# Wider value products, full-height cross-attention queries, another issuing queue for the query spread and a pipelined drain in a fused attention, Mamba and cross-attention kernel

## The chip, the cores and the metric

The kernel runs on one core of one Trainium2 chip. The metric is the device time of one execution in microseconds, the median of several runs. One further execution was recorded by the hardware profiler; all rows below come from it.

## What is computed

32 sequences of 128 tokens with 256 features go through two layers, all in float32.

- Layer 0: attention with 16 heads of 16 features (query from x, key and value from the context), in which the scores are scaled by a distance effect worked out from a first softmax and its running sum, and a second softmax follows; then an output projection, a layer norm, a feed-forward block of 1024 and a second layer norm.
- Layer 1: a Mamba-2 block (normalisation, one wide input projection, a causal convolution of 4 taps, a scan over the tokens, gating, output projection), then cross attention with 8 heads of 32 features to the context, and a residual sum.

```python
scores = jnp.einsum('bqhd,bkhd->bhqk', q, k) * np.float32(1.0 / np.sqrt(dh))
scores = jnp.where(pad_mask[:, None, None, :], jnp.float32(-1000000000.0), scores)
p = jax.nn.softmax(scores, axis=-1)
ctx = jnp.einsum('bhqk,bkhd->bqhd', p, v).reshape(b, Lq, D)
return resid + ctx @ Wo
```

## The kernel before, in words

Sequences are worked on in 16 pairs (PAIR = 2, NP = 16). Every engine runs its own program, written out by hand and tied to the others by semaphores, and nothing is reordered at run time but weight loads. `run` (after line 300) is a software pipeline: an iteration has 64 slots, a pair takes four iterations (LAGS = 3), and in each slot the engine goes through the pairs in flight, the oldest first. The table `AT` says at which slot of its pair's life each step is put in its engine's program; slot 129 is slot 1 of the pair's third iteration. The slots set only the order within each engine; what time a step starts at comes from its waits. Iterations 0 to 3 are written out, 4 to 15 are a hardware loop, and 16 to 18 drain: in iteration 16 pair 15 ends its attention and feed-forward block while pair 14 is in Mamba, 17 holds the Mamba block of pair 15 and the cross attention of pair 14, and 18 only the cross attention of pair 15.

PSUM has eight banks with fixed owners: `scores` (2), `turned`, `attn_out`, `ffn`, `mamba` (2) and `cross`.

- The attention runs in 8 units a pair (4 heads each, one every 6 slots). TensorE adds a causal mask (line 1092, bf16) and scores 4 heads (line 1096) against `q0m`, in which all rows but those of one head are zero, so that all 128 rows take part. `q0m` is filled by four DMAs from `q0` (line 537), issued by ScalarE right after it has evicted the query (line 532). After the two softmaxes the weights are turned (line 1058), exponentiated (line 568) and multiplied with the values (line 1115): for each head its 128x128 weights are loaded and only the 17 columns of that head's `v0` are streamed (16 features and a column of ones, which gives the sum).
- A float32 product is issued as two instructions with a weight load each, so a group of four heads shows as 8 matmuls.
- Between the feed-forward block and Mamba the chain is: sum and moments, centring, scale and shift on GpSimd, squares on ScalarE (line 595), scaling (line 875), a turn on TensorE (`t_xn`, line 1051), its eviction by ScalarE (`xnT`, line 601), and the input projection (`xbc0`, line 1025).
- The cross attention (`cross_`) owns one bank, so its steps are in a row: k and v projections, the turned centred input, the query projection, then 4 units (4 heads each, one every 9 slots): pad mask (line 1236), scores (line 1065), maximum (line 965), shift (line 684), turn (line 1058), exponential (line 690), values (line 1249, 33 columns a head), reciprocal and product (lines 973 and 975). The next unit's mask waits for `co_ready` of the one before. The scores use only 64 of the 128 rows: `q1` holds the query twice, masked by the parity of the head, and `score` takes the half `r0:r0+64`. The eviction of the query (line 698) is four passes of 128x256, that of the centred input (line 693) one of 128x512.
- SyncE issues loads and stores in a fixed order: for each iteration i the wait for `v_proj` of pair i-1, the loads of xT and cT for pair i, then cTc for pair i-2, x for pair i and the store of pair i-3.

The eviction that feeds the spread reads in full:

```python
last.then_inc(q_ready.sem, 1)
act.wait_ge(q_ready.sem, q_ready.at(p, 1))
for j in range(4):
    act.dma_start(q0m[32 * j:32 * (j + 1), :, 2 * j:2 * j + 2, :],
                  q0[32 * j:32 * (j + 1), :, :, :]).then_inc(q_spread.sem, 16)
```

## Time and profile before

| what | value |
|---|---|
| median of 3 runs | 1583.86 us (1583.35 to 1585.25) |
| the profiled execution | 1590.81 us, span of its trace 1589.0 us |
| mean granted clock of TensorE | 0.902 of full speed |
| TensorE matmuls busy | 1416.8 us (89%) |
| TensorE weight loads busy | 1224.8 us (77%) |
| VectorE busy | 1170.2 us (74%) |
| ScalarE busy | 1057.4 us (67%) |
| GpSimd busy | 635.1 us (40%) |
| DMA traffic | 53.99 MB, mean 34 GB/s |

The engines work side by side, so the shares don't add up. TensorE works at one of two clock levels, 1.2 or 2.4 GHz; a granted clock of 0.5 means the lower one and 1.0 the higher, and a value between is the mean of a stretch. Matmuls overlap their neighbours, so what a matmul costs in a stream is the distance from the start of its group to the start of the next one and not its own duration. In the view of busy time by stage the columns are the stretch, its length, busy time of PE (matmuls), PEld (weight loads), DVE (VectorE), ACT (ScalarE) and POOL (GpSimd), each with its number of instructions, then the granted clock, the DMA share and GB/s. In a timeline they are the start, the length, the engine with its line, and in brackets the idle time before it with what ended it.

### The profile page before, as it was taken

To read this page: it belongs to the slowest core of one execution; us is meant where nothing else is said; L and a number is where in the kernel's file an instruction comes from. 1 tells how busy PE (TensorE), PEld (TensorE's weight loads), DVE (VectorE), ACT (ScalarE), POOL (GpSimd) and SP (SyncE) were. 2 spreads that over 40 slices of the span, in tenths; PEclk is the share of its full clock that TensorE was granted. 3 is DMA by queue.
4 is the path that set the end of the run, shared out by engine and by line. 5 is a ranking of instruction groups with operands and counts; after the bars stand their busy time and mean duration, and the time that the engine had idled before them with its cause. 6 is when DMAs were issued, how large, how long until landed. Compare 5 with 4: busy or idle time off the path is not lost.

```text
span 1589.0 us, 26010 instructions
## 1 busy us (share of the span) xinstructions
PE 1416.8 (89%) x8392; PEld 1224.8 (77%) x8392; DVE 1170.2 (74%) x2161; ACT 1057.4 (67%) x2549; POOL 635.1 (40%) x514
## 2 busy tenths in 40 slices
PE   3667799999999999999999999999999999998776
PEld 2667687887878797888879797888879797877564
DVE  2847786959697886969597886959697887955531
ACT  2546657767686867768686867768686767763621
POOL 3446352535345352535345352535345352621000
PEclk8569889999999999999999999999999999999975
DMA  6001101110101000110101101110101101000000
GB/s 215 14 20 31 50 1 27 48 28 28 47 27 41 32 20 26 46 26 27 46 27 37 36 20 26 45 28 27 46 27 33 40 20 26 33 7 34 33 8 7
DMA packets 33065, 53.99 MB, mean 34 GB/s; under 512 B 5249, under 2 KB 23169, under 8 KB 30721
## 3 DMA queue, kind: packets, MB, share of 16 engines
q1 hardware_dynamic: 25216, 28.19, 5.6%
q10 hardware_dynamic: 7808, 25.30, 5.2%
q8 instruction: 21, 0.34, 0.1%
q14 instruction: 20, 0.16, 0.0%
HBM read 40.76 MB, written 4.33 MB: 28 GB/s over the span
## 4 chain that ended last, share of the span: by engine, by line
PE 62%; DVE 15%; ACT 10%; issue 7%; ACTq 3%; POOL 1%; DMA 1%; SPq 0%; DVEq 0%; POOLq 0%
PE mamba L1025 13%; PE ffn L1145 7%; PE ffn L1025 7%; PE scores L1096 5%; PE cross L1025 4%; PE attn_out L1115 4%; PE cross L1065 3%; PE mamba L1191 3%; PE turned L1058 3%; PE cross L1249 3%; ACTq L537 2%; DVE e L812 2%; ACT q L532 2%; PE cross L1058 2%; DVE xh L785 2%
## 5 line engine op out<-in xcount | busy, mean ns | idle before, releaser
L454 POOL TENSOR_TENSOR dec<-e,distg 128x512 f32<-128x512 f32 x128 | 166.9, 1304 | 444.1 <-DVE e L812 286.9
L443 POOL TENSOR_TENSOR dec<-dec,m 128x512 f32<-128x512 f32 x128 | 142.3, 1112 | 110.3 <-DVE m L827 110.3
L457 POOL TENSOR_TENSOR dec<-dec,rz 128x512 f32<-128x512 f32 x128 | 161.2, 1259 | 47.9 <-DVE rz L817 40.4
L899 DVE SCALAR_TENSOR_TENSOR acc<-mamba,convw,acc 128x254 f32<-128x254 f32 (+2 forms) x288 | 115.4, 469 | 87.5 <-ACT acc L615 87.5
L812 DVE TENSOR_TENSOR_SCAN e<-keep,e 128x516 f32<-128x516 f32 x128 | 168.3, 1315 | 0.1
L549 ACT ACTIVATE e<-scores,m 128x128 f32<-128x128 f32 x512 | 145.2, 373 | 18.5 <-DVE m L807 18.5
L1096 PEld LDWEIGHTS scores<-k,q0m 128*128 128x128 f32 x1024 | 142.5, 201 | 7.7 <-issue 0.6
L1115 PEld LDWEIGHTS attn_out<-v,e 128*128 128x128 f32 x1024 | 133.4, 199 | 16.9 <-issue 10.2
L1096 PE MATMUL scores<-k,q0m 128*128 128x128 f32 x1024 | 142.5, 285 | 0.0
L1025 PE MATMUL mamba<-xnT,win 128*128 128x256 f32 x384 | 115.2, 462 | 30.5 <-ACT xnT L601 30.0
L1115 PE MATMUL attn_out<-v,e 128*128 128x17 f32 x1024 | 132.4, 262 | 8.4 <-DVE att L835 3.9
L568 ACT ACTIVATE e<-turned 128x512 f32<-128x512 f32 x128 | 75.5, 590 | 87.4 <-PE turned L1058 87.2
L1025 PEld LDWEIGHTS mamba<-xnT,win 128*128 128x128 f32 x384 | 87.3, 234 | 47.8 <-issue 24.9
L555 ACT ACTIVATE dec<-dec,tiny_c 128x512 f32<-128x512 f32 x128 | 92.2, 721 | 45.3 <-POOL dec L457 45.3
L821 DVE SCALAR_TENSOR_TENSOR dec<-dec,sc 128x512 f32<-128x512 f32 x128 | 114.7, 896 | 7.1 <-ACT dec L563 7.0
L1058 PE MATMUL turned<-ident,dec 128*128 128x128 f32 x512 | 89.9, 304 | 30.5 <-POOL dec L443 30.5
L1145 PE MATMUL ffn<-w,hT 128*128 128x256 f32 x512 | 115.7, 379 | 0.0
L490 POOL TENSOR_TENSOR ez<-zc,ez 128x512 f32<-128x512 f32 x32 | 50.4, 1573 | 149.0 <-ACT ez L641 149.0
L807 DVE TENSOR_REDUCE m<-scores 128x4 f32<-128x512 f32 x128 | 87.1, 680 | 30.0 <-PE scores L1096 30.0
L1145 PEld LDWEIGHTS ffn<-w,hT 128*128 128x128 f32 x512 | 95.0, 190 | 11.6
L1058 PEld LDWEIGHTS turned<-ident,dec 128*128 128x128 f32 x512 | 66.8, 158 | 38.9 <-issue 32.4
L1025 PE MATMUL ffn<-bT_hi,w_hi 128*128 128x256 f32 x256 | 87.7, 343 | 6.7 <-DVE hT L854 6.7
(180 smaller groups left out, 3581.6 us busy)
## 6 DMA issues: line engine op xcount, KB each, us to landing
decay_all<-decay_d ACTq DMA_DIRECT2D x16, 1024.0 KB, 4.7
q0m<-q ACTq DMA_DIRECT2D x64, 128.0 KB, 2.4
xT<-in_xT SPq DMA_DIRECT2D x16, 256.0 KB, 2.6
cT<-in_cR SPq DMA_DIRECT2D x16, 256.0 KB, 2.9
xin<-in_x SPq DMA_DIRECT2D x16, 256.0 KB, 2.7
cTc<-in_cT SPq DMA_DIRECT2D x16, 256.0 KB, 2.6
out<-co SPq DMA_DIRECT2D x16, 256.0 KB, 2.2
win<-in_win SPq DMA_DIRECT2D x1, 1288.0 KB
```

Source lines behind the costliest of these rows:

```text
L443: V.tensor_tensor(out_, in_, m.unsqueeze(2).broadcast_to([P, 4, P]), ALU.subtract).then_inc(done.sem, 1)
L454: V.tensor_tensor(d, e0[:, u % 2, :, 0:P], heads(distg[:, u % 4, :]), ALU.mult).then_inc(distanced.sem, 1)
L457: V.tensor_tensor(d, d, rz[:, u % 2, :].unsqueeze(2).broadcast_to([P, 4, P]), ALU.mult).then_inc(normed.sem, 1)
L549: last = S.activation(e0[:, u % 2, n_, 1:P + 1], scores[u % 2][:, n_ * P:(n_ + 1) * P], ACT.Exp, bias=m1[:, u % 2, n_:n_ + 1])
L812: V.tensor_tensor_scan(e, keep[:], e, 0.0, ALU.mult, ALU.add).then_inc(cumulated.sem, 1)
L821: V.scalar_tensor_tensor(dec0[:, u % 2, :], dec0[:, u % 2, :], 1e-5, sc0[:, u % 4, :], ALU.max, ALU.mult).then_inc(decayed.sem, 1)
L899: V.scalar_tensor_tensor(o, x_[:, :, 0:P - back], convw[:, m, k:k + 1], o, ALU.mult, ALU.add).then_inc(tap_done.sem, 1)
L1025: last = M.matmul(out_, w, x_, start=(n_ == 0), stop=(n_ == len(terms) - 1))
L1058: last = M.transpose(bank_[:, n_ * P:(n_ + 1) * P], src[:, n_ * P:(n_ + 1) * P], ident[:])
L1096: last = M.matmul(scores[u % 2][:, n_ * P:(n_ + 1) * P], q0m[:, n_ // 2, 2 * j + n_ % 2, b * P:(b + 1) * P], k0[:, n_ // 2, b * P:(b + 1) ...
L1115: last = M.matmul(attn_out[:, hd * (DH0 + 1):(hd + 1) * (DH0 + 1)], e1[:, u % 2, n_ * P:(n_ + 1) * P], v0[:, b, hd, :], start=True, stop=True)
L1145: last = M.matmul(ffn[:, b * D:(b + 1) * D], hT[:, k, b * P:(b + 1) * P], w2[:, k, :], start=(k == 0), stop=(k == FM - 1))
```

## The change

It has these parts.

1. **Wide value products.** The matmul of a head streams the `v0` columns of six heads (102) in place of 17, and that of `v1` three heads (99) in place of 33. The first 17 (33) columns are the head's own; the rest is written over by the heads that follow. `v0` and `v1` get room for five (two) more heads, and the second half of the heads in `attn_out` moves up by GAP0 = 85 columns.
2. **128-row cross queries.** `q1` becomes a zeroed buffer with four variants, each with the 32 rows of one head of four filled, so that lines like 1096 are used for the cross scores. The eviction of the query becomes four passes of 32 rows by 512 columns. The norm's weight and bias are applied in the eviction of the turned input, which becomes two passes of 128x256; the folded bias, its set-up steps and `half32` go. GpSimd clears `q1` first (128x2048).
3. **SyncE spread.** For all pairs but the first the four DMAs into `q0m` are issued by SyncE, after the loads of xT and cT of that pair.
4. **One buffer.** `xh3`, `co` and `res` are one tensor, so the centring of a pair (`cen3`) waits for the store of the pair before.
5. **Drain.** For pairs 14 and 15 the cross attention takes the four banks of the first attention, one for each unit, in a tighter order (`LAST`), with its k and v projections 25 and 24 slots ahead of the scores.
6. **Order.** Most entries of `AT` move by some slots. Those named in the prediction: `q` 0 to 2, `q1` 194 to 197, `t_h` 193 to 194, `xh3T` 191 to 193, `res` 242 to 247, `cen3` 191 to 190, while `t_xn` 131, `xnT` 129 and `xbc0` 132 stay.

```diff
+WIDE0, WIDE1 = 6, 3
+GAP0 = (WIDE0 - 1) * (DH0 + 1)
...
-    "qp": 1, "q": 0, "kp": 2, "k": 1, "vp": 28, "v": 30, "score": 5, "max1": 7, "take": 12, "exp1": 11, "scan": 14,
-    "k1": 188, "k1ev": 186, "v1": 190, "v1ev": 191, "mom3": 186, "rs3": 190, "cen3": 191, "t_h": 193, "xh3T": 191,
-    "q1": 194, "q1ev": 196, "score3": 201, "max3": 203, "less3": 204, "turn3": 206, "exp3": 205, "av3": 207,
-    "co": 208, "t_co": 236, "coT": 235, "wo1": 241, "res": 242,
+    "qp": 1, "q": 2, "kp": 2, "k": 1, "vp": 21, "v": 29, "score": 5, "max1": 6, "take": 12, "exp1": 9, "scan": 14,
+    "k1": 189, "k1ev": 187, "v1": 191, "v1ev": 191, "mom3": 189, "rs3": 186, "cen3": 190, "t_h": 194, "xh3T": 193,
+    "q1": 197, "q1ev": 197, "score3": 201, "max3": 203, "less3": 204, "turn3": 205, "exp3": 205, "av3": 207,
+    "co": 208, "t_co": 238, "coT": 237, "wo1": 241, "res": 247,
+}

+LAST = {
+    "k1": ("score3", [-25]), "k1ev": ("score3", [-22]), "v1": ("score3", [-24]), "v1ev": ("score3", [-19]),
+    "score3": ("score3", [0, 1, 2, 3]), "max3": ("score3", [1, 2, 3, 4]), "less3": ("score3", [2, 3, 5, 7]),
+    "turn3": ("score3", [3, 5, 6, 8]), "exp3": ("score3", [4, 6, 8, 9]), "av3": ("score3", [5, 7, 9, 10]),
+    "co": ("score3", [6, 8, 10, 11]),
 }
...
-        v0 = sb("v0", [P, PAIR, H0, DH0 + 1])
+        v0 = sb("v0", [P, PAIR, H0 + WIDE0 - 1, DH0 + 1])
...
-        v1 = sb("v1", [P, PAIR, H1, DH1 + 1])
+        v1 = sb("v1", [P, PAIR, H1 + WIDE1 - 1, DH1 + 1])
...
-        q1 = sb("q1", [P, KC, 2, T2])
+        q1 = sb("q1", [P, KC, 4, T2])
...
+        res = xh3 = co
 
...
 
-        def unit3(t, name):
+        def ends(p):
+
+            return isinstance(p, int) and p >= NP - 2
+
+        def unit3(t, name, p):
+            if ends(p) and name in LAST:
+                ref, offsets = LAST[name]
+                return offsets.index(t - AT[ref]) if t - AT[ref] in offsets else None
             return unit(t, name, UC, US3)
+
+        def once3(t, name, p):
+            return unit3(t, name, p) == 0
+
+        def bank3(p, v):
+            return [scores[0], scores[1], turned, attn_out][v] if ends(p) else cross
+
+        def sc3_(p, v):
+            return sc0[:, v, :] if ends(p) else sc3[:, 0, :]
+
+        def e3_(p, v):
...
+        def spread_q(queue, p):
+
+            queue.wait_ge(q_ready.sem, q_ready.at(p, 1))
+            for j in range(4):
+                queue.dma_start(q0m[32 * j:32 * (j + 1), :, 2 * j:2 * j + 2, :],
+                                q0[32 * j:32 * (j + 1), :, :, :]).then_inc(q_spread.sem, 16)
...
                 if i:
                     eng.wait_ge(v_proj.sem, v_proj.at(i - 1, 1))
                     load_a(i)
+                    spread_q(eng, i)
                 if i >= 2:
...
 
+            V.memset(q1[:].rearrange("q c n t -> q (c n t)"), 0.0)
...
-                    act.wait_ge(q_ready.sem, q_ready.at(p, 1))
-                    for j in range(4):
-                        act.dma_start(q0m[32 * j:32 * (j + 1), :, 2 * j:2 * j + 2, :],
-                                      q0[32 * j:32 * (j + 1), :, :, :]).then_inc(q_spread.sem, 16)
+                    if isinstance(p, int) and p == 0:
+                        spread_q(act, p)
                 u = unit(t, "take")
...
                     act.wait_ge(xh3_turned.sem, xh3_turned.at(p, 1))
-                    S.activation(flat(xh3T), cross[:], ACT.Copy).then_inc(xh3T_ready.sem, 1)
+                    for c in range(KC):
+                        last = S.activation(xh3T[:, c, :], cross[:, c * T2:(c + 1) * T2], ACT.Identity,
+                                            bias=lb_c[:, c:c + 1], scale=lw_c[:, c:c + 1])
+                    last.then_inc(xh3T_ready.sem, 1)
                 if at(t, "q1ev"):
                     act.wait_ge(q1_proj.sem, q1_proj.at(p, 1))
-                    for c in range(KC):
-                        for par in range(2):
-                            last = S.activation(q1[:, c, par, :], cross[:, c * T2:(c + 1) * T2], ACT.Identity,
-                                                bias=qb1[:, c, par:par + 1], scale=half32[:, par:par + 1])
+                    for n_ in range(4):
+                        rows_ = slice(DH1 * n_, DH1 * (n_ + 1))
+                        last = S.activation(q1[rows_, :, n_, :], cross[rows_, :].rearrange("q (c t) -> q c t", c=KC),
+                                            ACT.Copy, scale=1.0 / math.sqrt(DH1))
...
                 if at(t, "cen3"):
                     dve.wait_ge(rs3_done.sem, rs3_done.at(p, 1))
-                    dve.wait_ge(xh3_turned.sem, xh3_turned.at(p - 1, 1))
+                    dve.wait_ge(stored.sem, stored.at(p, 0))
                     centre(xh3, h, mv3, rs3, xh3_ready)
...
-                        last = M.matmul(attn_out[:, hd * (DH0 + 1):(hd + 1) * (DH0 + 1)],
-                                        e1[:, u % 2, n_ * P:(n_ + 1) * P], v0[:, b, hd, :], start=True, stop=True)
+                        at_ = hd * (DH0 + 1) + (n_ // 2) * GAP0
+                        last = M.matmul(attn_out[:, at_:at_ + WIDE0 * (DH0 + 1)], e1[:, u % 2, n_ * P:(n_ + 1) * P],
+                                        v0[:, b, hd:hd + WIDE0, :].rearrange("q n d -> q (n d)"), start=True, stop=True)
                     last.then_inc(weighed.sem, 1)
 
...
             def cross_(t, p):
-                if at(t, "k1"):
+                if once3(t, "k1", p):
                     pe.wait_ge(c_loaded.sem, c_loaded.at(p, 16))
-                    pe.wait_ge(out_ready.sem, out_ready.at(p - 1, 1))
-                    project(cross, [wk1], [cTc]).then_inc(k1_proj.sem, 1)
-                if at(t, "v1"):
-                    pe.wait_ge(k1_ready.sem, k1_ready.at(p, 1))
-                    project_tokens(cross, tokens([cTc]), [wv1]).then_inc(v1_proj.sem, 1)
+                    if ends(p):
+                        pe.wait_ge(att_ready.sem, att_ready.at(NP - 1, PAIR))
+                        if ends(p - 1):
+                            pe.wait_ge(co_ready.sem, co_ready.at(p - 1, UC))
+                    else:
+                        pe.wait_ge(out_ready.sem, out_ready.at(p - 1, 1))
+                    project(bank3(p, 2), [wk1], [cTc]).then_inc(k1_proj.sem, 1)
+                if once3(t, "v1", p):
+                    if not ends(p):
+                        pe.wait_ge(k1_ready.sem, k1_ready.at(p, 1))
+                    project_tokens(bank3(p, 3), tokens([cTc]), [wv1]).then_inc(v1_proj.sem, 1)
                 if at(t, "t_h"):
                     pe.wait_ge(xh3_ready.sem, xh3_ready.at(p, 1))
-                    pe.wait_ge(v1_ready.sem, v1_ready.at(p, 1))
+                    if ends(p):
...
-                v = unit3(t, "score3")
+                v = unit3(t, "score3", p)
                 if v is not None:
                     if v == 0:
                         pe.wait_ge(q1_ready.sem, q1_ready.at(p, 1))
-                    else:
+                    elif not ends(p):
                         pe.wait_ge(co_ready.sem, co_ready.at(p, v))
-                    M.matmul(cross[:].rearrange("q (n k) -> q n k", n=4), ident_b[:],
+                    if ends(p) and v == 0:
+                        pe.wait_ge(k1_ready.sem, k1_ready.at(p, 1))
+                        pe.wait_ge(v1_ready.sem, v1_ready.at(p, 1))
+                    M.matmul(bank3(p, v)[:].rearrange("q (n k) -> q n k", n=4), ident_b[:],
                              padmask[:].unsqueeze(1).broadcast_to([P, 4, P]), start=True, stop=False)
-                    score(cross, q1, k1, 64 * (v % 2), 64, v // 2, first=False).then_inc(scored3.sem, 1)
-                v = unit3(t, "turn3")
+                    b, jj = divmod(v, 2)
+                    for n_ in range(4):
+                        last = M.matmul(bank3(p, v)[:, n_ * P:(n_ + 1) * P],
+                                        q1[:, n_ // 2, 2 * jj + n_ % 2, b * P:(b + 1) * P],
+                                        k1[:, n_ // 2, b * P:(b + 1) * P], start=False, stop=n_ == 3)
+                    last.then_inc(scored3.sem, 1)
+                v = unit3(t, "turn3", p)
                 if v is not None:
                     pe.wait_ge(less3.sem, less3.at(p, v + 1))
-                    turn_heads(cross, sc3[:, 0, :]).then_inc(turned3.sem, 1)
-                v = unit3(t, "av3")
+                    turn_heads(bank3(p, v), sc3_(p, v)).then_inc(turned3.sem, 1)
+                v = unit3(t, "av3", p)
                 if v is not None:
                     b, jj = divmod(v, 2)
                     pe.wait_ge(exp3.sem, exp3.at(p, v + 1))
                     for n_ in range(4):
                         hd = 4 * (n_ // 2) + 2 * jj + n_ % 2
-                        last = M.matmul(cross[:, n_ * (DH1 + 1):(n_ + 1) * (DH1 + 1)],
-                                        e3[:, 0, n_ * P:(n_ + 1) * P], v1[:, b, hd, :], start=True, stop=True)
+                        last = M.matmul(bank3(p, v)[:, n_ * (DH1 + 1):(n_ + WIDE1) * (DH1 + 1)],
+                                        e3_(p, v)[:, n_ * P:(n_ + 1) * P],
+                                        v1[:, b, hd:hd + WIDE1, :].rearrange("q n d -> q (n d)"), start=True, stop=True)
                     last.then_inc(weighed3.sem, 1)
```

## Rows read from the trace of the kernel before

**Rows 1.** Busy time by stage: steady loop, iteration 17, last four cross units.

```profile
331.00:1315.30 984.30, 932.87 (x5745) 812.70 (x5744) 789.57 (x1463) 720.75 (x1749) 430.11 (x342) 0.94 0.11 32
...
1479.70:1531.50 51.80, 42.26 (x186) 32.61 (x187) 29.44 (x56) 25.68 (x59) 2.76 (x2) 0.74 0.05 21
1545.70:1580.10 34.40, 21.42 (x84) 16.68 (x84) 4.66 (x12) 6.95 (x20) 0.00 (x0) 0.54 0.00 0
```

**Rows 2.** The same view in steps of 3 us within one iteration.

```profile
874.00:877.00 3.00, 1.64 (x5) 1.35 (x6) 0.00 (x0) 2.38 (x5) 0.89 (x1) 0.84 0.54 122
877.00:880.00 3.00, 3.00 (x10) 2.45 (x9) 0.31 (x1) 1.06 (x3) 0.00 (x0) 0.59 0.00 0
...
907.00:910.00 3.00, 2.00 (x17) 1.67 (x16) 3.00 (x5) 2.74 (x8) 2.92 (x2) 1.00 0.95 333
910.00:913.00 3.00, 2.61 (x14) 2.23 (x13) 2.97 (x5) 2.97 (x7) 1.62 (x2) 0.53 0.04 16
```

**Rows 3.** Timeline of TensorE: start, length, what. Groups at the full clock.

```profile
856.21 0.96 PE L1115 MATMUL attn_out<-v,e 128*128 128x17 f32 x8
857.02 0.63 PE L1058 MATMUL turned<-ident,dec 128*128 128x128 f32 x4
...
881.04 0.38 PE L1092 MATMUL scores<-later_b,ident_b 128*128 128x512 bf16 x1
881.26 1.05 PE L1096 MATMUL scores<-k,q0m 128*128 128x128 f32 x8
882.15 0.38 PE L1236 MATMUL cross<-padmask,ident_b 128*128 128x512 bf16 x1
...
883.54 0.62 PE L1115 MATMUL attn_out<-v,e 128*128 128x17 f32 x4
...
909.25 1.10 PE L1249 MATMUL cross<-v,e 128*128 128x33 f32 x8 [0.69 <-ACT e L690]
```

**Rows 4.** Timeline of all engines where the input of Mamba is handed over.

```profile
870.00 1.92 ACT L532 ACTIVATE q<-scores,qb,half 128x256 f32<-128x256 f32 x4
...
870.26 1.89 PE L1025 MATMUL scores<-cT,wk 128*128 128x256 f32 x8
...
871.96 2.55 ACTq L537 DMA_DIRECT2D q0m<-q  x4
871.99 0.60 PE L1051 MATMUL ffn<-ident,s 128*128 128x128 f32 x4
...
874.62 0.60 ACT L601 ACTIVATE xnT<-ffn 128x512 f32<-128x512 f32 x1 [2.70 <-issue]
...
875.36 1.86 PE L1025 MATMUL mamba<-xnT,win 128*128 128x256 f32 x5 [1.98 <-ACT xnT L601]
```

**Rows 5.** Waits in the steady loop: total, times, longest.

```profile
PE mamba L1025 <- ACT xnT L601: 21.8, 11, 2.0
```

**Rows 6.** DMA issues: size of each and median us from issue to landing.

```profile
q0m<-q ACTq DMA_DIRECT2D x64, 128.0 KB, 2.4
```

**Rows 7.** Timeline of a store and the centring after it, steady loop.

```profile
939.13 0.40 SPq L385 DMA_DIRECT2D out<-co  x1
...
954.62 1.69 DVE L785 TENSOR_SCALAR xh<-h,mv,rs 128x256 f32<-128x256 f32 x2
```

**Rows 8.** Timeline of the first instructions of GpSimd.

```profile
0.74 3.51 POOL L419 MEMSET q0m<- 128x4096 f32 x1 [0.29 <-POOLq L1331]
```

**Rows 9.** Timeline of the drain's last iteration.

```profile
1538.03 0.73 DVE L785 TENSOR_SCALAR xh<-h,mv,rs 128x256 f32<-128x256 f32 x2 [0.76 <-ACT rs L524]
...
1540.41 0.63 PE L1051 MATMUL cross<-ident,xh 128*128 128x128 f32 x4 [0.78 <-ACT v L675]
...
1545.74 0.39 PE L1236 MATMUL cross<-padmask,ident_b 128*128 128x512 bf16 x1 [2.02 <-ACT q L698]
1546.06 1.16 PE L1065 MATMUL cross<-k,q 64*128 64x128 f32 x8
...
1554.02 2.07 PE L1065 MATMUL cross<-k,q 64*128 64x128 f32 x8
```

More of the change, by code:

```diff
@@ L19 @@
+import math
 from contextlib import ExitStack
@@ L217, in build @@
         cTc = sb("cTc", [P, KC, T2])
-        xh3 = sb("xh3", [P, PAIR, D])
         k1 = sb("k1", [P, KC, T2])
-        v1 = sb("v1", [P, PAIR, H1, DH1 + 1])
+        v1 = sb("v1", [P, PAIR, H1 + WIDE1 - 1, DH1 + 1])
         st3 = sb("st3", [P, PAIR, 6])
@@ L231, in build @@
         co = sb("co", [P, PAIR, D])
-        res = co
+        res = xh3 = co
         scores = [bank("scores0"), bank("scores1")]
@@ L353, in build @@
             (dtb[:], a["dt_bias"]), (nega[:], a["A_log"]), (eye4[:], a["eye4"]), (dskip_r[:], rows(a["D_skip"], HM)),
-            (mask8[:], rows(a["mask"], P)), (half32[:], a["half32"]),
+            (mask8[:], rows(a["mask"], P)),
             (lw_c[:], a["ca_ln_w"]), (lb_c[:], a["ca_ln_b"]), (wq1[:], a["wq1"]),
@@ L403, in _ @@
                 load_a(i)
+                spread_q(eng, i)
                 load_c(i - 2, False)
@@ L760, in set_up_normed @@
                     set_up_biases()
-                step(V.tensor_scalar(wq1[:, c, :], wq1[:, c, :], lw_c[:, c:c + 1], None, ALU.mult))
                 step(V.tensor_scalar(raw_w1[c], raw_w1[c], ln1w_c[:, c:c + 1], None, ALU.mult))
@@ L767, in set_up_biases @@
                 dve.wait_ge(set_up.sem, n[0])
-                for c in range(KC):
-                    for par in range(2):
-                        step(V.tensor_tensor(qb1[:, c, par:par + 1], cross[:, c:c + 1], half32[:, par:par + 1], ALU.mult))
                 step(V.tensor_tensor(b1[:], b1[:], cross[:, KC:KC + FM], ALU.add))
@@ L997, in _, with set_up_ffn_bias @@
             pe.wait_ge(set_up.sem, SETUP_A)
-            def set_up_query_bias():
+            def set_up_ffn_bias(lo, hi):
                 pe.wait_ge(loaded.sem, ALL_LOADED)
-                for c in range(KC):
-                    for k in range(KC):
-                        M.matmul(cross[:, c:c + 1], wq1[:, k, c * P:(c + 1) * P], lb_c[:, k:k + 1],
-                                 start=(k == 0), stop=(k == KC - 1))
-            def set_up_ffn_bias(lo, hi):
                 pe.wait_ge(set_up.sem, SETUP_TENSOR)
@@ L1058, in turn_heads @@
                     last = M.transpose(bank_[:, n_ * P:(n_ + 1) * P], src[:, n_ * P:(n_ + 1) * P], ident[:])
-                return last
-            def score(bank_, q, k, r0, nrow, b, first=True):
-                for c in range(KC):
-                    for par in range(2):
-                        n_ = 2 * c + par
-                        last = M.matmul(bank_[:, n_ * P:(n_ + 1) * P], q[r0:r0 + nrow, c, par, b * P:(b + 1) * P],
-                                        k[r0:r0 + nrow, c, b * P:(b + 1) * P], start=first,
-                                        stop=first or n_ == 3)
                 return last
@@ L1269 @@
 SETUP_TENSOR = SETUP_A + 1 + 3 + KC * 2 + 4
-SETUP_DONE = SETUP_TENSOR + 1 + 2 * KC + 1 + KC * 4
+SETUP_DONE = SETUP_TENSOR + 1 + 1 + KC * 3
 def layouts(inputs):
```

56 lines of the change are left out of this document (31 added, 25 removed), and 24 rows, old and new, of the table AT.

## The prediction

> **What bounds the kernel now.** I read the busy time by stage first. In the steady loop TensorE is busy 933 of 984 us, VectorE 790, ScalarE 721 [rows 1]: TensorE sets the pace, and VectorE, at 80%, is the next. The loop's stretch holds 11 beats (a beat is one iteration, from one pair's query projection to the next), so a beat is 984.3 / 11 = 89.5 us; with the two like it on either side there are 13.
>
> The reader is to see two losses inside a busy engine. The first is the clock: its mean is 0.94 in the loop, and as there are two levels only, a share of (1 - 0.94) x 2 = 12%, or 10.7 us a beat, runs at 1.2 GHz. In steps of 3 us the falls stand at two places of the beat, behind 874 to 877, where TensorE had 1.64 us of work in five matmuls, and behind 907 to 910, where it had 2.00 [rows 2]. What ran there is a turn, a gap and value products of 17 or 33 columns [rows 3, 4]. The second loss is the gap itself: in every beat the input projection of Mamba waits 2.0 us for `xnT` (11 times in 11 [rows 5]), and that eviction did not wait for TensorE. ScalarE stood 2.7 us in "issue", because it was putting out the four spread DMAs, 2.55 us, with the turned data ready since about 872.6 [rows 4].
>
> Last, the drain: the four cross units of pair 15 take 34.4 us one after the other, with TensorE busy 21.4, ScalarE 7.0, VectorE 4.7 [rows 1]. They share one bank, so nothing overlaps.
>
> **The change part by part**, as us per beat.
>
> a) *Spread by SyncE.* It takes 2.55 us of issue off ScalarE [rows 4]. `xnT` can follow the turn at once; left is a hand-over like the 0.7 us of others [rows 3, 9], partly behind a value product. Gain 2.0 - 0.4 = 1.6 (bounds 0 and 2.0). In the new order `q` stands behind `xnT` on ScalarE, so the spread starts later: from the end of `xnT` 1.92 for `q`, 2.5 for four issues, 2.4 to land [rows 4, 6], 6.8 us. Meanwhile TensorE has `xbc0` (16 matmuls of 256 columns at 216 ns, the pitch of kp: (871.99 - 870.26) / 8 [rows 4], so 3.5), `q1` (1.7) and a turn (0.45): 5.65. Up to 1.2 us shows before unit 0's scores; if all of that cover is gone, 6.8. I take 0.5. On SyncE the spread, its wait for `q_ready` and four issues, stands behind the loads of xT and cT and ahead of cTc, x and the store. Those are wanted half a beat later or more, so they cost nothing; if the spread were held, they would be late together.
>
> b) *128-row cross scores.* Mask and scores of the full-height form take 882.15 - 881.04 = 1.11 us, those of the 64-row form 883.54 - 882.15 = 1.39 [rows 3]. Four units a beat: gain 4 x 0.28 = 1.1 (bounds 0.9 and 1.3, as the pitch is read to 0.05).
>
> c) *Wide value products.* 8 matmuls of 17 columns take 857.02 - 856.21 = 0.81 us, 101 ns each; 8 of 128 columns take 882.15 - 881.26 = 0.89, 111 ns each [rows 3]. So the weight load sets the pitch and 102 or 99 columns hide under it: cost between 0 and 12 groups x 0.08 = 1.0, taken 0.4. If they did not hide, the slope from 128 to 256 columns (216 - 111 = 105 ns, 0.82 ns a column) gives 85 x 0.82 = 70 ns x 64 and 66 x 0.82 = 54 ns x 32 a beat: 6.2 us.
>
> d) *The clock.* At the low level the same 8 score matmuls take 2.07 us and at the high one 1.16 [rows 9], so the 10.7 us cost about 5 (bounds 0 and 5.3). The change acts on both places before a fall: the gap of 2.0 shrinks, and the value products stream six and three times the columns in the same time. I expect both falls gone in most beats, but the margin can't be read from the trace: gain 4.0.
>
> e) *ScalarE's evictions.* Four passes of 512 columns (0.60 each, as `xnT`) for 1.92, two of 256 (0.48) for 0.60 [rows 4]: +0.5 and +0.4. At 721 of 984 us [rows 1], and 2.55 of issue lighter, ScalarE hides them, but not in the drain.
>
> f) *cen3 waits for the store.* Store at 939.1, centring at 954.6 [rows 7]. `res` moves five slots of 1.4 us later, so 15 us become about 8, against 2 to land: nothing. If this cover went, t_h and q1 would be late.
>
> g) *New order and what is late next.* Take a) to d) off and a beat is near 83 us, with VectorE at 790 / 11 = 71.8 [rows 1], 87%. Work that waited under slow matmuls now shows. I take 1.0 (between 0 and 5).
>
> Sum a beat: 1.6 - 0.5 + 1.1 - 0.4 + 4.0 - 1.0 = 4.8; 13 beats: 62. The first three beats have more holes and less to gain: 5 (0 to 15). Clearing `q1` (half of `q0m`, whose clearing takes 3.5 [rows 8]) puts up to 1.75 on GpSimd ahead of the set-up, of which I take 1.
>
> h) *Drain.* Iteration 18: `xh3` is ready at 1538.8, but the turn waited for the v projection until 1540.4 [rows 9]; both projections are now ahead: gain 1.6, less 0.9 of e). The 34.4 us of the units [rows 1] become at most TensorE's 21.4 in a row, and half of that once the clock is up; with a first unit's latency of some 8 (34.4 / 4) before the rest flows, I take 15: gain 19. Iteration 17: 51.8 us at a clock of 0.74, TensorE busy 42.3 [rows 1]. The units leave the stretch in which Mamba is waited for, but pair 15's two projections enter it: gain 4 (0 to 10). Iteration 16: 2. Sum 1.6 - 0.9 + 19 + 4 + 2 = 26 (15 to 38).
>
> In all 62 + 5 - 1 + 26 = 92 us. The profiled execution took 1590.8 us (span 1589.0), which would become 1499. It lies 7 us above the median, 1583.9, which becomes **1492**.
>
> **The rivals.**
>
> *1. The clock falls as before.* Then d) is 0: 1492 + 13 x 4.0 = 1544. For it: the two places keep their turns, hand-overs and waits, and TensorE there is no busier by the profile, as a product of 102 columns is as long in a stream as one of 17. Against: the gap of 2.0 goes. The Trainium skill's page "TensorE: Matmul & The Clock Gate", in its section on the clock gate, has the clock follow how busy the engine is and warns of idle gaps between bursts; by it streaming more columns in the same busy time would bring nothing and the time would be this rival's. Its Part 4 adds that transposes don't count as busy, which speaks against a clock held by turns. The rows lean the other way: the second fall comes after work whose longest gap is 0.7 [rows 2, 3].
>
> *2. Another wait takes TensorE's place.* VectorE runs in order at 72 us a beat, and the moved entries are untested by anything in the trace. If g) is 4.0 and not 1.0: 1492 + 39 = 1531.
>
> *3. The spread becomes the new wait (slower).* Place: unit 0's scores. If nothing covers the 6.8 us of a), TensorE idles 6.3 more than I took, and so long a gap would bring a fall of its own in place of those removed: d) goes to 0. A beat then costs 4.8 - 6.3 - 4.0 = -5.5, 71 us over 13; with 5 - 1 + 26 = 30 gained elsewhere: 1584 + 71 - 30 = 1625. It decides from 7 us a beat of new loss ((62 + 30) / 13). Against: `xbc0`, `q1` and a turn stand in program order before that wait.
>
> *4. The wide products don't hide.* 13 x (6.2 - 0.4) = 75: 1567. Against it is the pitch of 111 ns at 128 columns.
>
> *5. All goes well:* no new waits, no fall left: 13 x (2.0 + 1.1 + 5.3) = 109, drain 36, start 5: 1434.
>
> *6. The drain does not shorten*, since Mamba's chain and not the cross units ends it; 1492 + 15 = 1507, within the forecast's own range.
>
> **How the numbers follow.** Forecast 1492 (own range 1468 to 1515): 0.48. Rival 1: 0.18. Rival 2: 0.15. Rival 3: 0.06. Rival 4: 0.03. Rival 5: 0.08. Nothing of it in the measurement: 0.02. The range takes in the forecast and rivals 1 and 2 and half of 5, with 5 us around them: 1450 to 1550. Faster by over 0.2% (3 us, about what a measurement of this kernel tells from no change): all but 3 and the last, 0.48 + 0.18 + 0.15 + 0.03 + 0.08 = 0.92, of which I take 0.91; same 0.03; slower 0.06.
>
> **What would show each step.** Right: in the loop a granted clock of 0.98 or more; the wait of the input projection for `xnT` at 0.7 us or less and "issue" gone from ScalarE there; mask and cross scores at 1.11 us; groups of wide products still 0.81 to 0.89 apart from what follows; beats of 84 to 85.5 us; cross units of the last iteration in some 15 us. Wrong: a clock still at 0.94 (rival 1), TensorE waiting for the `q0m` DMA in each beat (rival 3), beats near 88 at a high clock with TensorE waiting for VectorE or ScalarE (rival 2), value products 170 ns apart (rival 4).

## The result, and the profile after

| | before | after |
|---|---|---|
| median, us | 1584.55 (1583.35 to 1586.03, 4 runs) | 1486.52 (1483.44 to 1491.53, 4 runs) |
| profiled execution, us (span) | 1590.8 (1589.0) | 1491.5 (1489.7) |
| mean granted clock | 0.902 | 0.956 |
| a beat of the loop, us | 89.5 | 83.6 |

The ratio is 0.9384 [0.9355, 0.9413]: faster by 6.2%, and 5.5 us under the forecast of 1492. The total came out; its make-up did not in several terms, and the experiments are about that.

The page of the kernel after: busy time of each engine, the chain that ended last by engine.

```profile
PE 1327.1 (89%) x8384; PEld 1158.9 (78%) x8384; DVE 1166.0 (78%) x2155; ACT 1058.5 (71%) x2565; POOL 675.0 (45%) x515
...
DVE 39%; PE 30%; issue 13%; ACT 7%; POOL 5%; DMA 3%; SPq 2%; DVEq 1%; ACTq 0%; POOLq 0%
```

TensorE is busy for the same 89% of the span, and a reader of the shares alone would see no new bound. The chain tells it: it ran for 62% over TensorE before (VectorE 15%), and now for 39% over VectorE and 30% over TensorE.

Busy time by stage after (columns as in [rows 1]): the steady loop's 11 beats, a part of the last iterations, the stretch from Mamba's output projection to the first unit, the four units.

```profile
319.30:1238.70 919.40, 876.43 (x5745) 769.87 (x5744) 788.81 (x1463) 722.08 (x1761) 460.92 (x342) 1.00 0.11 35
1400.00:1450.00 50.00, 41.19 (x206) 33.47 (x206) 28.07 (x55) 25.23 (x56) 2.53 (x2) 0.80 0.06 22
1451.80:1470.00 18.20, 11.16 (x28) 8.03 (x28) 2.61 (x8) 5.69 (x14) 0.00 (x0) 0.67 0.04 13
1470.00:1483.10 13.10, 12.21 (x85) 11.17 (x85) 4.66 (x12) 6.53 (x20) 0.00 (x0) 0.87 0.00 0
```

A beat is 919.4 / 11 = 83.6 us, and the loop runs at a clock of 1.00 where it had 0.94 [rows 1]. With the span cut at the query projections of pairs 4 and 15, the gain falls so: up to the loop 331.0 - 319.3 = 11.7 us (the forecast has 5 - 1 + one beat of 4.8 = 8.8), loop 64.9 (11 x 4.8 = 52.8), from there to the end 273.7 - 251.0 = 22.7 (26 + 4.8 = 30.8).

The waits of TensorE after, from 400 to 1200 us: total, times, longest.

```profile
PE mamba L1216 <- DVE decay_all L965: 8.8, 9, 1.0
PE cross L1291 <- ACT e L728: 8.1, 19, 0.6
PE cross L1273 <- DVE co L1014: 6.8, 9, 0.8
PE ffn L1058 <- DVE hT L893: 6.5, 9, 0.7
...
PE scores L1116 <- DMA q0m<-q: 3.1, 10, 0.3
```

The wait of the input projection for `xnT`, 2.0 us in each beat of before [rows 5], is not among them. The new wait for the spread is 0.3 us. What is left is spread thin: no row above 1 us a beat.

Timeline of all engines of the kernel after where Mamba's input is handed over.

```profile
825.10 0.66 PE L1084 MATMUL ffn<-ident,s 128*128 128x128 f32 x4
...
825.79 0.60 ACT L635 ACTIVATE xnT<-ffn 128x512 f32<-128x512 f32 x1
...
826.28 1.93 ACT L568 ACTIVATE q<-scores,qb,half 128x256 f32<-128x256 f32 x4
826.53 1.99 PE L1058 MATMUL mamba<-xnT,win 128*128 128x256 f32 x8
...
828.24 2.56 SPq L391 DMA_DIRECT2D q0m<-q  x4
...
832.71 0.39 PE L1116 MATMUL scores<-later_b,ident_b 128*128 128x512 bf16 x1 [0.30 <-DMA q0m<-q]
```

`xnT` starts 0.69 us after the turn does, ahead of `q`; in [rows 4] it started 2.6 us after it, behind `q` and four issues. The spread is now on SyncE and starts later, 832.7 - 826.4 = 6.3 us from the end of `xnT` to the scores (forecast 6.8); `xbc0`, `q1` and a turn cover all but 0.3.

Timeline of TensorE after, a cross unit's scores and the value products behind them.

```profile
833.82 0.38 PE L1273 MATMUL cross<-padmask,ident_b 128*128 128x512 bf16 x1
...
834.93 1.03 PE L1140 MATMUL attn_out<-v,e 128*128 128x102 f32 x8
835.80 0.38 PE L1116 MATMUL scores<-later_b,ident_b 128*128 128x512 bf16 x1
```

Mask and scores: 834.93 - 833.82 = 1.11 us, as the full-height form had in [rows 3] (64-row form: 1.39). Eight value products of 102 columns: 0.87, against 0.81 for 17 columns [rows 3].

### The profile page after: what moved, and what is told of

It is laid out like the page before. It is cut to its first block, busy times and chain, and to the rows that moved or that the text cites. A ratio compares the mean times of both kernels' runs of the same rounds, so it can differ in the third digit from the quotient of the medians.

```text
span 1489.7 us, 25962 instructions
## 1 busy us (share of the span) xinstructions
PE 1327.1 (89%) x8384; PEld 1158.9 (78%) x8384; DVE 1166.0 (78%) x2155; ACT 1058.5 (71%) x2565; POOL 675.0 (45%) x515
## 4 chain that ended last, share of the span: by engine, by line
DVE 39%; PE 30%; issue 13%; ACT 7%; POOL 5%; DMA 3%; SPq 2%; DVEq 1%; ACTq 0%; POOLq 0%
PE ffn L1170 8%; DVE decay_all L954 7%; PE mamba L1058 5%; DVE e L849 5%; DVE m L844 4%; DVE acc L938 3%; DMA q0m<-q 3%; PE attn_out L1140 3%; PE mamba L1216 3%; PE cross L1058 3%; DVE dec L858 2%; DVE acc L945 2%; ACT q L568 2%; SPq L391 2%; DVE decay_all L965 2%
## 5 line engine op out<-in xcount | busy, mean ns | idle before, releaser
L490 POOL TENSOR_TENSOR dec<-e,distg 128x512 f32<-128x512 f32 x128 | 185.8, 1452 | 418.7 <-DVE e L849 251.2
L849 DVE TENSOR_TENSOR_SCAN e<-keep,e 128x516 f32<-128x516 f32 x128 | 181.4, 1417 | 0.1
L1140 PE MATMUL attn_out<-v,e 128*128 128x102 f32 x1024 | 142.0, 284 | 4.4 <-ACT e L602 4.4
L1170 PE MATMUL ffn<-w,hT 128*128 128x256 f32 x512 | 121.0, 391 | 0.0
L954 DVE TENSOR_TENSOR_SCAN decay_all<-decay_all,eye 128x512 f32<-128x512 f32 x64 | 118.4, 1870 | 2.2 <-DMA decay_all<-decay_d 2.2
L858 DVE SCALAR_TENSOR_TENSOR dec<-dec,sc 128x512 f32<-128x512 f32 x128 | 97.9, 765 | 12.5 <-ACT dec L597 12.5
L1091 PE MATMUL turned<-ident,dec 128*128 128x128 f32 x512 | 81.2, 283 | 22.9 <-POOL dec L479 22.8
L1058 PE MATMUL mamba<-xnT,win 128*128 128x256 f32 x384 | 96.0, 395 | 0.7 <-ACT xnT L635 0.7
L864 DVE TENSOR_REDUCE m<-dec 128x4 f32<-128x512 f32 x128 | 87.8, 686 | 5.5
L1058 PE MATMUL ffn<-bT_hi,w_hi 128*128 128x256 f32 x256 | 77.0, 301 | 14.3 <-DVE hT L893 11.9
```

The costliest lines, as they stand in the source:

```text
L490: V.tensor_tensor(d, e0[:, u % 2, :, 0:P], heads(distg[:, u % 4, :]), ALU.mult).then_inc(distanced.sem, 1)
L849: V.tensor_tensor_scan(e, keep[:], e, 0.0, ALU.mult, ALU.add).then_inc(cumulated.sem, 1)
L954: V.tensor_tensor_scan(g[:, k // 2, (k % 2) * 512:(k % 2 + 1) * 512], decay_all[:, k // 2, (k % 2) * 4:(k % 2 + 1) * 4, :].rearrange("q n ...
L1058: last = M.matmul(out_, w, x_, start=(n_ == 0), stop=(n_ == len(terms) - 1))
L1091: last = M.transpose(bank_[:, n_ * P:(n_ + 1) * P], src[:, n_ * P:(n_ + 1) * P], ident[:])
L1140: last = M.matmul(attn_out[:, at_:at_ + WIDE0 * (DH0 + 1)], e1[:, u % 2, n_ * P:(n_ + 1) * P], v0[:, b, hd:hd + WIDE0, :].rearrange("q n d ...
```

## The experiments

Theory: four parts add up, the clock is the largest of them (4.0 us a beat), and TensorE sets the pace. Against it stand two others: the wide columns bring nothing (rival 1), and the order or the spread alone holds the gain. Each part was taken out of the kernel after, and put alone into the kernel before. Ratios are to the kernel before on the same chip; beats and clocks are of the loop in the one profiled execution of each, so a few tenths of a beat need the ratio's support.

| kernel | ratio [95%] | beat | clock |
|---|---|---|---|
| after | 0.9384 [0.9355, 0.9413] | 83.6 | 1.00 |
| after, narrow value products | 0.9522 [0.9495, 0.9549] | 84.2 | 0.99 |
| after, spread on ScalarE | 0.9490 [0.9464, 0.9515] | 84.8 | 0.99 |
| after, old order | 0.9568 [0.9530, 0.9606] | 85.8 | 0.98 |
| after, 64-row scores | 0.9469 [0.9445, 0.9494] | 83.9 | 0.99 |
| after, no pipelining at the end | 0.9543 [0.9505, 0.9581] | 83.8 | 0.99 |
| before + wide products | 0.9933 [0.9913, 0.9953] | 88.7 | 0.99 |
| before + spread on SyncE | 0.9682 [0.9639, 0.9724] | 85.4 | 0.96 |
| before + new order | 0.9732 [0.9692, 0.9772] | 85.5 | 0.97 |
| before + wide + spread | 0.9741 [0.9708, 0.9774] | 86.6 | 0.98 |
| after, a semaphore per unit | 0.9324 [0.9297, 0.9351] | 83.2 | 0.99 |
| the same, `q` ahead of `xnT` | 0.9475 [0.9444, 0.9506] | 85.4 | 0.99 |
| after, no pad mask | 0.9337 [0.9309, 0.9365] | 83.4 | 0.99 |

### Taking parts out of the kernel after

**Narrow value products.**

```diff
-WIDE0, WIDE1 = 6, 3
+WIDE0, WIDE1 = 1, 1
```

> The changed kernel with the value products back at one head (17 and 33 columns), all else kept. Theory W (the wide columns hold the clock): the granted clock of the loop falls back to 0.94 to 0.96, at the two places of before, and a beat of 83.5 us grows by 3 to 5 us: 1525 to 1550 us. Rival G (the clock was held because the 2.0 us gap ahead of Mamba's input projection went): the clock stays at 0.98 or more and the time at 1485 to 1497 us. In both the pitch of a group of 8 value products shrinks by at most 0.06 us.

The beat is 84.2 us and the clock 0.99. Seven of the 11 beats run at the full clock and take 83.1 us, as in the kernel after (83.2); in three the clock is low for 6.8 us and the beat is 86.5, and one lies between. The kernel after has two beats with 3.4 us at the low level. Its busy time over a beat at the full clock and over one with such a fall:

```profile
486.70:569.90 83.20, 79.42 (x525) 69.80 (x524) 71.77 (x133) 65.71 (x161) 42.06 (x32) 1.00 0.11 35
569.90:654.70 84.80, 80.95 (x524) 71.00 (x523) 71.37 (x133) 65.56 (x161) 41.49 (x32) 0.98 0.11 34
```

So in these two kernels time at the low level is paid at half its length: 1.6 us for 3.4, and 86.5 - 83.1 = 3.4 for 6.8. The columns' share in the new order is still only 0.6 us a beat, as the order with its short hand-over already keeps the clock up in most beats. In the whole run they are worth 1.4%. Neither expectation held in full: the clock stayed up as rival G had it, and the time rose all the same.

**Spread on ScalarE.**

```diff
-                    if isinstance(p, int) and p == 0:
-                        spread_q(act, p)
+                    spread_q(act, p)
```

and `spread_q` taken off SyncE.

> The changed kernel with the four spread DMAs of every pair issued by ScalarE again, in the new order. Theory S (my step a: SyncE's issuing brought the 1.6 us a beat): the wait of Mamba's input projection for xnT returns to about 2 us a beat, 1505 to 1520 us. Rival O (the new order did it, since it puts xnT ahead of the query's eviction on ScalarE): that wait stays under 0.7 us a beat, and only ScalarE's later work is pushed by 2.55 us, 1487 to 1500 us.

1.2 us a beat, and not through `xnT`: TensorE does not wait for it here, since the new order has `xnT` ahead of `q`. So rival O held for the wait. The 2.55 us of issue now delay what follows `q` on ScalarE, as `q1`:

```profile
PE cross L1270 <- ACT q L736: 3.7, 10, 0.4
```

**Old order.** The table of slots of the kernel before, in the kernel after.

```diff
-    "qp": 1, "q": 2, "kp": 2, "k": 1, "vp": 21, "v": 29, "score": 5, "max1": 6, "take": 12, "exp1": 9, "scan": 14,
+    "qp": 1, "q": 0, "kp": 2, "k": 1, "vp": 28, "v": 30, "score": 5, "max1": 7, "take": 12, "exp1": 11, "scan": 14,
...
```

> The changed kernel with the table of slots of before; wide products, 128-row cross scores, SyncE spread, one buffer and the drain kept. Theory S: without DMAs on ScalarE the old order hands xnT over in 0.7 us too and the clock is held by the wide products: 1490 to 1505 us. Rival O (the order is worth much by itself): the wait for xnT or another one stands in the old order, beats of 85.5 to 88 us, 1510 to 1545 us.

2.2 us a beat, the dearest of the parts, at a clock of 0.98, as rival O had it. TensorE waits for VectorE (waits from 400 to 1200 us):

```profile
PE ffn L1058 <- DVE hT L893: 9.9, 7, 1.9
PE attn_out L1140 <- DVE v L837: 8.4, 9, 0.9
```

**64-row cross scores.**

```diff
-                                        q1[:, n_ // 2, 2 * jj + n_ % 2, b * P:(b + 1) * P],
-                                        k1[:, n_ // 2, b * P:(b + 1) * P], start=False, stop=n_ == 3)
+                                        q1[64 * jj:64 * jj + 64, n_ // 2, 2 * jj + n_ % 2, b * P:(b + 1) * P],
+                                        k1[64 * jj:64 * jj + 64, n_ // 2, b * P:(b + 1) * P], start=False, stop=n_ == 3)
```

> The changed kernel with each cross-score matmul using only the 64 rows that hold its heads, the same sums. Theory (step b: the 64-row form itself costs 0.28 us a unit on TensorE's path): mask and scores take 1.39 us again in place of 1.11, and as TensorE is 95% busy the beat grows by 0.9 to 1.2 us: 1498 to 1503 us. Rival (VectorE or a wait hides it): the pitch is 1.39 but the time stays within 3 us of 1486.5.

The timeline of TensorE has the price of the form as forecast, 838.20 - 836.81 = 1.39 us against 1.11:

```profile
836.81 0.38 PE L1273 MATMUL cross<-padmask,ident_b 128*128 128x512 bf16 x1
...
838.20 1.14 PE L1140 MATMUL attn_out<-v,e 128*128 128x102 f32 x8
```

TensorE's busy time in the loop rises from 876.4 to 890.7 us, 1.3 a beat, but the loop only by 923.4 - 919.4 = 4.0, 0.4 a beat. The ratios put it at 0.9% of the whole run, the first beats and the drain included, more than those 0.4. So the beat grew much less than the theory expected, and the time more than the rival did.

**No pipelining at the end.** `ends(p)` always false, so all cross units share one bank.

```diff
-            return isinstance(p, int) and p >= NP - 2
+            return False
```

> The changed kernel with the pipelined drain undone: pairs 14 and 15 in the one cross bank like the others. Step h put 22 to 26 us on it. From the trace after, its units took 13 us in place of 34.4, so the last iteration gives back 20 to 23 us; iteration 17 by my reading little, as pair 15's two projections stood in Mamba's way there: 1505 to 1512 us. Rival (the cross units in iteration 17 cost Mamba as much as I took, 4 us or more): 1513 us or more.

From the last query projection to the end it takes 1512.0 - 1240.1 = 271.9 us against 251.0: the pipelining is worth 21 us by the profile, 1.6% by the ratios, and nothing in the loop (83.8). The time, 1513.7 us, lies on the border between the two expectations.

### Putting parts alone into the kernel before

**Wide products alone.** `WIDE0, WIDE1 = 6, 3`, the value tiles and the products widened as in the change.

> The kernel before with wide value products alone (its order, its spread on ScalarE, its cross scores and drain). The narrow run of the new order kept a clock of 0.99 in the loop, so the columns can't be all of it. Theory W2 (in the order of before, with its 2.0 us gap, the columns are what is missing): the second fall of a beat goes and the first mostly stays, clock 0.97 to 0.98, beats of 85.5 to 87.5 us, 1530 to 1560 us. Rival G2 (the gap decides, columns don't): the clock stays at 0.94 and the time within 0.5% of before.

The clock answers and the time does not: 0.99 for 0.94, and 0.7% gained. The busy time by stage of the kernel before, from 400 to 1200 us:

```profile
400.00:1200.00 800.00, 759.06 (x4667) 661.05 (x4666) 639.72 (x1194) 585.51 (x1424) 350.79 (x277) 0.94 0.11 33
```

and the same stretch of this kernel:

```profile
400.00:1200.00 800.00, 737.85 (x4699) 634.93 (x4698) 653.02 (x1198) 590.27 (x1432) 353.20 (x279) 0.99 0.11 33
```

TensorE's time fell, and its idle time in 800 us rose from 41 to 62. Its waits tell where:

```profile
PE mamba L1029 <- ACT xnT L603: 17.4, 9, 2.0
...
PE ffn L1029 <- DVE hT L858: 14.3, 9, 1.8
```

The gap before Mamba stays, and a second one opens in every beat, where the kernel before had it twice, with 2.1 us in all: VectorE's `hT` comes when it came, and TensorE is there earlier. With (0.99 - 0.94) x 2 x 89.5 = 9 us a beat less at the low level, the beat gained 0.8. Neither expectation held: the clock rose above that of W2, and the beat stayed above it.

**Spread on SyncE alone.**

```diff
-                    act.wait_ge(q_ready.sem, q_ready.at(p, 1))
-                    for j in range(4):
-                        act.dma_start(q0m[32 * j:32 * (j + 1), :, 2 * j:2 * j + 2, :],
-                                      q0[32 * j:32 * (j + 1), :, :, :]).then_inc(q_spread.sem, 16)
+                    if isinstance(p, int) and p == 0:
+                        spread_q(act, p)
...
+                    spread_q(eng, i)
```

> The kernel before with the spread issued by SyncE alone. The wait for xnT falls from 2.0 to 0.7 us or less a beat in each theory. Theory W2: the first fall goes with the gap, the second, among the narrow products, stays: clock 0.96, beats of 86 to 87.5 us, 1540 to 1560 us. Rival G2 (gap decides all): both falls go, beats of 84 to 85 us, 1515 to 1530 us. Rival N: the gap only moves to unit 0's scores and nothing changes beyond 0.5%.

4.1 us a beat (89.5 to 85.4), for a gap of 2.0: every beat still has 6.8 us at the low level. The traces tell the rest. The kernel before has one beat with only this same fall of the clock; here it is, and below it a beat of this kernel:

```profile
421.10:508.40 87.30, 82.98 (x524) 72.67 (x523) 71.72 (x133) 65.59 (x159) 39.51 (x32) 0.96 0.11 33
582.00:667.30 85.30, 82.98 (x524) 72.68 (x523) 71.74 (x133) 65.59 (x159) 39.54 (x32) 0.96 0.11 34
```

At the same clock and with the same 82.98 us of TensorE's work the beat is 2.0 us shorter: that is the gap. The other ten beats of the kernel before are low for 3.4 us or more besides, and take 88.8 to 90.8 us; in eight of them that fall starts right behind the gap. So the remaining 2.1 go with the fall behind the gap. Theory W2 held for the falls. TensorE no longer waits for `xnT`; the wait of `xnT` itself is now for the turn, as a hand-over should be:

```profile
ACT xnT L608 <- PE ffn L1058: 6.9, 10, 0.7
```

**New order alone.** The new table in the kernel before (the swap of the diff under "Old order", the other way round).

> The kernel before with the new table of slots alone: narrow products, spread on ScalarE, 64-row cross scores, old drain. If the order is the largest part (the loop of the narrow run and of the ScalarE-spread run both stayed at 0.99 and 84 to 85 us): beats of 85 to 86.5 us, clock 0.97 or more, 1525 to 1545 us. If the parts need each other: clock 0.95 or less, 1555 to 1585 us.

4.0 us a beat, again without the wait for `xnT`, as the table puts `xnT` ahead of `q` and its four issues. Most beats alternate between 83.9 us (no fall of the clock) and 86.8 (10.2 us at the low level), so here the fall costs 2.9 us, less than half its length. The two parts cure the same gap in two ways: 4.1 and 4.0 alone, but 1.2 and 2.2 when the other is there.

**Wide products and spread, old order.**

> The kernel before with wide products and SyncE spread together (its order, 64-row cross scores, old drain). Alone, the columns brought 0.8 us a beat at a clock of 0.99 and the spread 4.2 us at 0.96. Theory P (once ScalarE is free TensorE sets the pace, so now the clock is worth what step d said): clock 0.98 or more and beats of 82.5 to 84 us, 1510 to 1520 us. Rival Q (the old order has another chain at 85 us; the clock still brings nothing): beats of 84.8 to 86 us, 1528 to 1542 us.

The loop takes 86.6 us a beat, longer than with the spread alone (85.4), though the clock is higher (0.98, 0.96). The ratios agree in sign, their intervals overlap. The beat is above both expectations. The wait for `hT` is back:

```profile
PE ffn L1036 <- DVE hT L865: 14.5, 9, 1.8
```

What stands ahead of `hT` on VectorE has grown too. The decay scans (line 926) take 1396 ns each in the mean and 2140 at most, where with the spread alone they take 1204 and 1225; that is 88.1 us in all for 75.8. In the beat around 630 us the last thing of length before `hT` is such a scan of 2.13 us that started beside a product of GpSimd. No run takes this away, so it is the likely cause and not a shown one.

### What bounds the kernel after

The chain that ended last, in the middle of the loop of the kernel after: start, length, where.

```profile
743.09 1.94 ACT q L568 x4
745.04 0.64 SPq L391
...
747.03 2.39 DMA q0m<-q
749.54 0.39 PE scores L1116
...
777.91 4.28 DVE decay_all L954 x2
...
798.69 1.57 DVE decay_all L965
800.30 2.00 PE mamba L1216 x16
```

It runs over `q`, the four issues on SyncE one after the other, their landing, and VectorE's scans. All four units wait for all four spread DMAs, though unit u reads the rows of the u-th alone. Hence the next three.

**A semaphore for each unit's spread.**

```diff
-        q_spread = sig("q_spread", 64)
+        q_spread = [sig(f"q_spread{j}", 16) for j in range(4)]
...
-                    if u == 0:
-                        pe.wait_ge(q_spread.sem, q_spread.at(p, 64))
+                    if u < 4:
+                        pe.wait_ge(q_spread[u].sem, q_spread[u].at(p, 16))
```

> The changed kernel, in which each score unit waits for its own one of the four spread DMAs (four semaphores) and not unit 0 for all. Theory C (the chain over q, SyncE's four issues and the landing sets the beat of the changed kernel): unit 0 starts 1.8 us earlier, and the beat of 83.2 shrinks by 0.5 to 1.8 us: 1463 to 1480 us. Rival (TensorE at 95% or VectorE leaves no room): within 4 us of 1486.5.

This is the fastest kernel of the study, 1477.03 us. Its interval ends at 0.9351, where that of the kernel after begins at 0.9355. The wait for `q0m` is gone, and the time is as theory C expected. The loop gains 0.4 us a beat, and the stretch ahead of it, from the query projection of pair 0 to that of pair 4, 307.4 - 298.8 = 8.6 us, which was not expected.

**The same, with `q` ahead of `xnT`** (`"q": 2` to `"q": 0`): the gap of [rows 4] brought back without a DMA on ScalarE. The time is 26.6 us above the split run's, as the rival had it.

> The same with the query's eviction two slots earlier, ahead of xh3T and xnT on ScalarE as in the kernel before. Theory C: the spread lands about 2 us earlier still, but xnT is 1.9 us later and TensorE waits for it (up to 1.3 us more): within 5 us of the split run on either side. Rival: the wait for xnT weighs more, as before: 8 us or more slower than the split run.

```profile
PE mamba L1059 <- ACT xnT L636: 16.9, 10, 1.7
```

A wait of 1.7 us costs 85.4 - 83.2 = 2.2 us a beat. The mean clock is 0.99 in both, but nearly every second beat has a fall of 3.4 us, right behind the gap:

```profile
829.50:915.70 86.20, 81.03 (x524) 71.07 (x523) 71.77 (x133) 65.63 (x161) 42.02 (x32) 0.98 0.11 34
915.70:1000.20 84.50, 79.32 (x525) 69.82 (x524) 71.77 (x133) 65.60 (x161) 42.02 (x32) 1.00 0.11 34
```

The split kernel's beats without a fall take 82.7 us. So the wait itself costs 84.5 - 82.7 = 1.8 us, what it lasts, and the rest of the 2.2 are the falls behind it, at 86.2 - 84.5 = 1.7 us each.

**No pad mask.** The mask's product ahead of the cross scores is left out, so this kernel does not apply the padding mask.

```diff
-                    M.matmul(bank3(p, v)[:].rearrange("q (n k) -> q n k", n=4), ident_b[:],
-                             padmask[:].unsqueeze(1).broadcast_to([P, 4, P]), start=True, stop=False)
```

> The changed kernel without the pad-mask product of the cross scores (the mask is left out; it is all zero here). It takes 0.22 us of TensorE's time four times a beat, 0.9 us. If TensorE's work sets the beat: 0.8 to 0.9 us a beat less, 1474 to 1477 us. If the chain over SyncE and VectorE does: 0.3 us a beat or less, 1482 to 1487 us (the 64-row run added 1.1 us a beat of TensorE's work and the loop's beat grew by 0.3 us).

0.2 us a beat, 0.5% in all, the intervals overlapping: the loop did as the chain's expectation had it. So work taken off TensorE at this place comes back in small part, as with the 64-row scores.

## Why the forecast's total held and its steps did not

**a) Spread, and g) order: mis-sized, and g) with the wrong sign.** The forecast had 1.6 - 0.5 for the one and a loss of 1.0 for the other. Each alone gave four us a beat. The new table moves `xnT` ahead of `q`, so the order removes the gap by itself; I read that table only for what it would make late. The 4.1 of the spread alone are the gap's 2.0 and some 2.1 for the fall of the clock behind it. The forecast had the gap in a), at 1.6, and the fall in d), so a) itself was near. The wait for the spread (forecast 0.5) is 0.3. The rival that had it become the new wait is shown false.

**b) 128-row scores: pitch right, worth wrong.** 1.39 to 1.11 us as forecast, but 0.4 us of the loop's beat for 1.1. The term took TensorE's saving for the beat's saving, which holds only while TensorE's work sets the pace.

**c) Wide products hide:** 0.87 us a group against 0.81 [rows 3], inside the bounds; rival 4 is out.

**d) The clock: the mechanism right, its worth not.** The forecast let the shorter gap and the wide columns together end both falls, for 4.0 us a beat. Both falls are gone from most beats. The columns alone lifted the loop's clock from 0.94 to 0.99 with nothing else changed. Rival 1, and with it the rule on busy share of the Trainium skill's page "TensorE: Matmul & The Clock Gate", section on the clock gate, would have had no change there. The rows of the wide products alone speak against it: the gap of 2.0 us stays, a second of 1.8 opens, TensorE's busy time falls from 759 to 738 of 800 us (in part because its products are shorter at the higher level), and the clock rose all the same.

What failed is the price, which I set at half the time at the low level, from a group of matmuls in a row [rows 9]. It depends on what stands behind TensorE. In the kernel after it is right, 1.6 us for a fall of 3.4. In the old order with the wide products it is not: 9 us less at the low level gained 0.8, as the time saved turned into waits for VectorE's `hT`. The columns and the spread together in the old order test a), c) and d) at once: 89.5 - 86.6 = 2.9 us for 1.6 - 0.4 + 4.0 = 5.2. Rival 2 named the cause (another wait takes TensorE's place, 3 us a beat). In the new order the waits are short (0.7 to 1.0 us each), but there the order and the spread had already ended most of the falls, and 0.6 was left for the columns.

**e) and f) hold.** ScalarE is busy 722 us in the loop for 721, with `q1`'s evictions at 2.39 us for 1.93, and no wait of the kernel after names the store.

**h) The drain: 22.7 for 30.8,** the loop-like beat included. The timeline of the last two iterations after:

```profile
1399.83 3.78 PE L1058 MATMUL mamba<-xnT,win 128*128 128x256 f32 x8 [0.69 <-ACT xnT L635]
...
1451.84 6.32 PE L1058 MATMUL mamba<-wout,dtx 128*128 128x256 f32 x16 [0.69 <-ACT dtx L682]
...
1463.83 3.73 PE L1058 MATMUL cross<-xh3T,wq 128*128 128x256 f32 x8 [1.11 <-ACT xh3T L732]
1467.60 2.39 ACT L739 ACTIVATE q<-cross 32x512 f32<-32x512 f32 x4 [3.82 <-PE cross L1058]
1470.04 0.39 PE L1273 MATMUL scores<-padmask,ident_b 128*128 128x512 bf16 x1 [2.48 <-ACT q L739]
...
1483.09 0.66 PE L1084 MATMUL cross<-ident,co 128*128 128x128 f32 x4 [0.60 <-DVE co L1014]
```

The units take 1483.09 - 1470.04 = 13.1 us, better than the 15 forecast (34.4 before [rows 1]). But from the output projection to the first unit it is now 18.2 us at a clock of 0.67, with eight products of `q1` in 3.73 us and the slower eviction of e). The busy time of the kernel before in the same stretch, at a clock of 1.00:

```profile
1531.50:1545.70 14.20, 10.07 (x44) 7.78 (x44) 2.61 (x8) 5.16 (x13) 0.00 (x0) 1.00 0.06 20
```

So 4.0 us of the units' gain are given back ahead of them. With 2.3 us less behind the units, iteration 18 gains 21.3 - 4.0 + 2.3 = 19.6 for a forecast of 19.7, so two misses cancelled. Iteration 17 gave none of its 4: 1480.3 to 1531.5 was 51.2 us, 1399.8 to 1451.8 is 52.0. That stretch hangs on Mamba's chain, at a clock of 0.74 before [rows 1] and 0.80 after, and taking cross units out of it did not shorten it. From the last query projection to there, 165.0 became 161.1: 3.9 for 6.8.

**Why the total was near nonetheless.** The loop gained more than forecast (5.9 for 4.8 a beat): the order brought time where a loss of 1.0 was forecast, and b) and, in the old order, d) brought less. The start gained 11.7 for 8.8, the drain 22.7 for 30.8. So errors of both signs met, and that they came out at 5.5 us is luck. How the 5.9 divide between order, spread and columns depends on which is put in first, so the total is no proof of the clock's 4.0.

**Left open.** Why the wide products make the spread's kernel no faster in the old order, beyond that TensorE then waits for `hT` and the scans ahead of it are longer. Why splitting the semaphore gives most of its gain ahead of the loop. And what VectorE's longer scans, below, cost the beat: no run took them away.

## What to carry to other kernels

Price a part twice, alone in the old kernel and taken out of the new one: two parts that cure the same wait look large alone and small together, and a part that saves an engine's time may save none of the loop's. Time at the low clock is worth half its length only while the engine's own work sets the pace; ask who delivers what it will want earlier. Look at beats one by one as well: a mean clock of 0.99 can hide a fall in every second beat. A DMA issue on a computing engine ahead of a hand-over holds the hand-over up, and here brought a fall of the clock besides (4.1 us a beat for 2.55 of issue); and each consumer should wait for its own transfer only.
